# Graph building on one core: the sums in PSUM begin with their first real matmul instead of a one-column clear

**Profile.** The page is one execution under the profiler, slowest core; times in us unless marked ns, Lnnn a source line. Parts: engine busy times, 40 slices in busy tenths (PEclk is TensorE's granted clock), DMA queues, the critical chain, the costliest instruction groups (busy, mean ns, idle before and its releaser), DMA issues.

```text
span 1760.5 us, 46492 instructions
## 1 busy us (share of the span) xinstructions
PE 1555.5 (88%) x13011; PEld 1203.9 (68%) x13012; DVE 923.0 (52%) x3136; ACT 804.4 (46%) x2168; POOL 199.2 (11%) x736
## 2 busy tenths in 40 slices
PE   0677889989888988888866999999999999999997
PEld 0423456656565665666445888888888888888886
DVE  3556789878788887887664222222222222222433
ACT  0357779878788887887654111111111111111000
POOL 1422222222111111111033000000000000000000
PEclk9999999999999999999788999999999999999999
DMA  2000000000000000000013000000000000002002
GB/s 95 1 1 1 1 2 0 1 1 0 1 1 1 1 1 1 1 1 1 1 52 119 22 21 21 19 21 21 21 21 19 19 21 21 21 18 99 22 25 77
DMA packets 29895, 34.85 MB, mean 20 GB/s; under 512 B 2648, under 2 KB 28741, under 8 KB 29672
## 3 DMA queue, kind: packets, MB, share of 16 engines
q1 hardware_dynamic: 29800, 33.88, 5.9%
HBM read 24.12 MB, written 9.75 MB: 19 GB/s over the span
## 4 chain that ended last, share of the span: by engine, by line
PE 77%; DVE 8%; issue 6%; ACT 3%; DVEq 2%; DMA 1%; POOLq 1%; SPq 1%; POOL 0%; ACTq 0%
PE ps L975 40%; PE ps L910 10%; PE ps L400 6%; PE ps L884 5%; PE ps L887 5%; PE ps L890 5%; PE ps L900 4%; PE ps L389 2%; DVE lo_rows L696 1%; DVEq L247 1%; DVE h L710 1%; DMA wgt_raw<-in_edge_weight 1%; DVE key_rows L698 1%; ACT lo_rows L462 1%; ACT wadj L474 1%
## 5 line engine op out<-in xcount | busy, mean ns | idle before, releaser
L975 PE MATMUL ps<-z,adj 128*128 128x256 f16 x6250 | 731.3, 273 | 3.4 <-DVE z L800 2.1
L975 PEld LDWEIGHTS ps<-z,adj 128*128 (+1 forms) x6250 | 609.6, 98 | 90.0 <-issue 4.8
L462 ACT ACTIVATE lo_rows<-lo_rows,scal 128x128 f16<-128x128 f16 x666 | 239.8, 400 | 81.1 <-DVE lo_rows L696 81.0
L884 PE MATMUL ps<-key_rows,lo_rows 128*128 128x400 f16 x666 | 235.0, 353 | 27.3 <-DVE key_rows L698 24.9
L910 PE MATMUL ps<-y,wadjT 128*128 (+1 forms) x1875 | 242.8, 277 | 4.3 <-ACT wadjT L486 2.3
L887 PE MATMUL ps<-key_rows,lo_rows 128*128 128x400 f16 x666 | 235.7, 354 | 2.6 <-ACT lo_rows L462 2.0
L890 PE MATMUL ps<-key_rows,lo_rows 128*128 128x400 f16 x666 | 235.9, 354 | 1.9 <-DVE lo_rows L702 1.0
L696 DVE TENSOR_SCALAR lo_rows<-iota_lo,scal 128x128 f16<-128x128 f16 x666 | 165.7, 249 | 109.7 <-issue 55.5
L910 PEld LDWEIGHTS ps<-y,wadjT 128*128 128x128 f16 x1875 | 182.1, 99 | 53.8 <-ACT wadjT L486 8.9
L363 POOL TENSOR_TENSOR scal<-tab,win_key 128x4 f32 (+1 forms) x666 | 144.9, 219 | 651.2 <-ACT lo_rows L462 273.6
L710 DVE TENSOR_TENSOR h<-ps,h 128x512 f32<-128x512 f32 (+1 forms) x325 | 203.6, 661 | 16.1 <-PE ps L910 15.8
(11 more groups left out here) (117 smaller groups left out, 1111.0 us busy)
## 6 DMA issues: line engine op xcount, KB each, us to landing
base_ring<-base_scratch SPq DMA_DIRECT2D x125, 128.0 KB, 2.0
x_scratch<-h SPq DMA_DIRECT2D x5, 640.0 KB, 2.9
base_scratch<-base_ring SPq DMA_DIRECT2D x25, 128.0 KB, 1.7
h<-x_scratch SPq DMA_DIRECT2D x1, 3200.0 KB, 11.3
h<-in_x SPq DMA_DIRECT2D x1, 3072.0 KB
result<-h SPq DMA_DIRECT2D x4, 640.0 KB
result<-h SPq DMA_DIRECT2D x1, 512.0 KB
w<-in_L_gnn_W SPq DMA_DIRECT2D x1, 256.0 KB, 10.7
```

The source lines that it names most:

```text
L462: nc.scalar.activation(rows[:, q, 1, :], rows[:, q, 0, :], ACT.Copy, scale=scal[:, s, q, 2:3]).then_inc(wh_made[s][q], 1)
L884: nc.tensor.matmul(ps[:, CNT + side, 0:NB * WIN], lo_rows[s][:, q, 0, :], keys, start=False, stop=True, skip_group_check=True)
L975: last = nc.tensor.matmul(ps[:, AGG + j, 0:width], adj[:, it * G + j, b, :], z[:, (1 - parity) * NB + b, half * D:half * D + width], start ...
```

**Timings so far.**

| | before |
|---|---|
| time, median of 3 runs | 1759.55 us (1756.76 to 1764.29) |
| profiled execution: its own time | 1762.26 us |
| profiled execution: span | 1760.5 us |
| granted TensorE clock, mean | 0.965 |
| busy over the span: TensorE, VectorE, ScalarE, GpSimd | 88%, 52%, 46%, 11% |
| busy in 400 to 500 us: TensorE, VectorE, ScalarE | 91.6, 83.2, 84.4 us |
| share of the chain that ended last: L975 (aggregation); L910; L884, L887, L890 (windows); L900 | 40%; 10%; 5% each; 4% |

**Reference program.**

```python
def L0(X, dst, src, weight, W, b):
    h = segment_sum(weight[:, None] * X[src], dst, 3125)
    return h @ W.T + b

def gcn_layer(x0, x):
    agg = segment_sum(x[src], dst, 3125) / maximum(deg, 1)[:, None]
    return (0.1 * x0 + 0.9 * agg) @ W1

def L1(x0):
    out = relu(gcn_layer(x0, x0))
    for _ in range(4):
        out = relu(gcn_layer(x0, out))
    return out

x = layernorm(x + L0(x, dst, src, edge_weight, W0, b0))
x = layernorm(x + L1(x))
```

**Modification.** Before, each window began with two matmuls of one column, one for each bank of the side, which wrote column 400 (just behind the 400 columns in use) with `start=True`; all real matmuls then ran with `start=False`. After, the two are gone. In the step that is always run, the first count matmul and the first weight matmul (high part) of chunk 0 have `start=True`; all others keep `start=False`. The waits for the two copies stay where they are.

```diff
                 pe.wait_ge(cnt_copied, w + 1)
                 pe.wait_ge(wgt_copied, w + 1)
 
-                for bank in (CNT + side, WGT + side):
-                    nc.tensor.matmul(ps[:, bank, NB * WIN:NB * WIN + 1], identh[:], identh[:, 0:1],
-                                     start=True, stop=True, skip_group_check=True)
-
                 def one_step(s, before, this, step):
                     for q in range(Q):
                         keys = key_rows[s][:, q].rearrange("p b j -> p (b j)")
+                        first = step is None and q == 0
                         pe.wait_ge(key_made[s][q], this)
                         nc.tensor.matmul(ps[:, CNT + side, 0:NB * WIN], lo_rows[s][:, q, 0, :], keys,
-                                         start=False, stop=True, skip_group_check=True)
+                                         start=first, stop=True, skip_group_check=True)
                         pe.wait_ge(wh_made[s][q], this)
                         nc.tensor.matmul(ps[:, WGT + side, 0:NB * WIN], lo_rows[s][:, q, 1, :], keys,
-                                         start=False, stop=True, skip_group_check=True)
+                                         start=first, stop=True, skip_group_check=True)
                         pe.wait_ge(wl_made[s][q], this)
                         nc.tensor.matmul(ps[:, WGT + side, 0:NB * WIN], lo_rows[s][:, q, 2, :], keys,
                                          start=False, stop=True, skip_group_check=True).then_inc(rows_used[s][q], 1)
```

**Predicted.** TensorE was taken to mostly set the pace in graph building, roughly 90 to 890 us. (201 - 48) x 0.06 leaves 9.2 us, taken as 8.5: 1759.55 - 8.5 = 1751 us, range 1743 to 1760.

**Outcome.** The kernel needs nearly the same time, 0.31% less.

The changed kernel took 1754.46 us (median of 15 runs, 1750.49 to 1758.37) against 1758.3 us before (15 runs, 1755.67 to 1765.64). The two medians lie 3.8 us apart and the two means 5.5. The ratio is 0.9969, with a 95% interval of 0.9955 to 0.9982: 0.31% faster, or 5.4 us of 1758.3 (3.2 to 7.9), and this is the gain that the rest explains. The median lies in the predicted range, and the gain is about two thirds of the 8.5 us that were forecast.

What follows compares the result with a forecast made beforehand.

Steps and rivals of the forecast that it cites:

- 8.5: Forecast gain in us in the graph-building stage: 9.2 us from (201 - 48) x 0.06, taken somewhat lower.
- 12.1: Most us that could be won in the graph-building stage: 201 windows, each first real matmul starting 0.06 us sooner.
- a clear costs far less than its row says: At each window's beginning, the two removed one-column matmuls cost 0.06 us between starts; their listed 164 ns is latency.
- nothing is added: At each window's first matmul: overwriting 400 columns takes the same length as adding, and both copy waits stay ahead.
- The feared other side: Before each window's first real matmul: weight load and waits expose about 0.1 us, kernel 8 us slower; chance 0.08.
- How many windows pay: Graph-building windows whose saving reaches the end: 201 - 48, at 0.06 us each, leaving 9.2 us.
- The 48: First real matmuls waiting for VectorE's one-hot keys, 0.52 us on average; the removed matmuls were taken as hidden there.
- the last copy (16 times): Waits at window beginnings that the removed matmuls followed, so their 0.06 us a window was still counted as won.

**Why the gain was 5.4 us and not 8.5 or 12.1.**

**The main cause of the measured outcome.** The 402 one-column matmuls took 0.05 us of TensorE's time for each window of 16 nodes, and the end moved by it in little more than the 110 of 201 windows in which TensorE sets the pace. A block has eight windows, at places 0 to 7; the 110 are places 3 to 7 of the 22 blocks in which TensorE also transposes and multiplies. 110 x 0.05 = 5.5 us, and the kernel became 5.4 us faster (3.2 to 7.9). Eight clears in front of just these 110 windows lengthened each of them by 0.20 us in the trace and gave 1773.5 us; eight in front of each of the other 91 windows gave 1758.2 us, still under the kernel before (ratio 0.9981, 0.9966 to 0.9996).

**That a clear costs far less than its row says: right.** The prediction did not count the 164 ns of a row but the distance between starts, 0.06 us a pair read at two decimals, about a tenth too much. The traces give 0.054 between the last transpose and the first real matmul with and without the pair (0.109 and 0.055 us), and windows 0.05 us shorter. The Trainium skill (TensorE: Matmul & The Clock Gate, section "Wait — 56ns, not 53.3ns?") says that matmuls do not start closer together than about 25 ns however few columns they have. The traces agree: with eight clears in a row the starts are 25 ns apart.

**That nothing is added: right.** A matmul that overwrites is as long as one that adds (0.33 us in the rows of both), and with the clears put back and the flag kept the kernel took 1759.4 us, a ratio of 0.9991 (0.9976 to 1.0006) to the kernel before. The feared other side, a weight load laid bare by about 0.1 us in every window, did not come: the load of the first real matmul starts 0.05 us ahead of it, under the last transposes.

**How many windows pay: the step that failed.** The prediction took all windows but 48, 153 of 201, and then took off a little. The 48 were the waits for VectorE's keys in TensorE's row of the first count matmul (line L884). It should have counted the windows in which TensorE is the pace, about 110 to 121.

First, the row was misread. Line L884 stands in every step, and a window can have many steps. In the trace of the kernel before, only 14 of the 48 waits stand right behind a window's clears; the other 34 stand at later steps, where no clear was, as in this one (start us, us, what, idle before and what ended it):

```profile
95.03 0.33 PE L890 MATMUL ps<-key_rows,lo_rows 128*128 128x400 f16 x1
95.70 0.34 PE L884 MATMUL ps<-key_rows,lo_rows 128*128 128x400 f16 x1 [0.34 <-DVE key_rows L698]
```

Second, 22 more windows hid their clears without a listed wait for keys. The prediction held that where the clears waited for the last copy (16 times) they still counted, since they came after it. In fact the keys came later still: all 16 waits are now waits for the keys, and of the 23 windows compared in the blocks that only build windows, 22 kept their length within 0.02 us (the one left opens a block). So the first real matmul followed the clears at once in 201 - 14 - 22 = 165 windows. That 153 is near to 165 is luck: the two errors go opposite ways.

Third, and this is where most of the missing gain went, the prediction looked for waits at the first matmul alone. Of the 165 windows, 44 are those at places 0 and 2 of the 22 blocks, and they did not become shorter (median 0.00 us). There the window's second matmul, the first with weights, can be the one that waits, for rows that ScalarE makes (L462). One window at place 0, its first and second matmul: before, after, and with eight clears put back ahead of it.

```profile
414.99 0.33 PE L884 MATMUL ps<-key_rows,lo_rows 128*128 128x400 f16 x1
415.47 0.34 PE L887 MATMUL ps<-key_rows,lo_rows 128*128 128x400 f16 x1 [0.16 <-ACT lo_rows L462]
```

```profile
410.63 0.33 PE L881 MATMUL ps<-key_rows,lo_rows 128*128 128x400 f16 x1
411.17 0.34 PE L884 MATMUL ps<-key_rows,lo_rows 128*128 128x400 f16 x1 [0.20 <-ACT lo_rows L462]
```

```profile
414.91 0.33 PE L885 MATMUL ps<-key_rows,lo_rows 128*128 128x400 f16 x1
415.25 0.34 PE L888 MATMUL ps<-key_rows,lo_rows 128*128 128x400 f16 x1
```

The two starts are 0.48 us apart before, 0.54 after and 0.34 with eight clears: what the first matmul wins or loses, the second waits more or less. At places 3 to 7 the distance is 0.17 us in every kernel. At place 0 it is over 0.2 in 21 of the 22 windows of the kernel before, at place 2 in 13 (with eight clears ahead, in 4: there they used up the wait). What paces the other windows at place 2 was not isolated.

Of the 14 windows whose wait for keys the row did show, 11 are block starts, at place 1 of every other one of the 22 blocks. The chain of waits of the kernel after the change, at one such start (start us, us, what):

```profile
380.23 1.01 DVE h L710 x2
381.24 1.55 issue
382.79 0.10 DVEq L732
...
382.93 1.84 DVEq L247
...
385.41 0.33 DVE key_rows L698
385.74 0.05 issue
385.79 0.34 PE ps L881
```

VectorE turns its loop (L732), loads the bounds of the block's windows into registers (L247, 1.84 us), and only then makes the keys that TensorE's first matmul at 385.79 us waits for. TensorE on the same stretch (start us, us, what, idle before and what ended it):

```profile
384.83 0.39 PE L897 MATMUL ps<-identh,wadj 128*128 128x128 f16 x4 [2.57 <-issue]
385.79 0.34 PE L881 MATMUL ps<-key_rows,lo_rows 128*128 128x400 f16 x1 [0.56 <-DVE key_rows L698]
```

A clear between these two rows would have cost nothing. Where VectorE does not turn its loop, the window at place 1 may pay its 0.05 us too (median 0.06 us over these 11), 0.6 us in all, too little to be told from the scatter of block starts: 110 windows that pay, or 121 with these.

**Where the gain was not lost.** It was not given back later: the aggregation after 890 us has the same work (L975 busy 731.3 us before, the same line 730.9 after). The granted clock is no part of the mechanism either: in both profiled executions it was 0.965 on average, with 29 stretches at 1.2 GHz that sum to 127 us before and 124 after.

**What to carry to other kernels.**

Price a small instruction by the distance between starts with and without it, not by its duration, and then count only the repetitions in which its engine is the last to be waited for. A wait that ends just ahead of an instruction does not put it on the path: look for the next wait behind it, at the second instruction as well as at the first, which may end later and swallow the saving. A row of waits counts every instruction of its line: see how many stand at the place that changes. Where a kernel works in blocks, read one whole block, its start included, and sort the gain by the place in the block; a quiet middle stretch overstates it.

**What the runs showed of the hardware.**

The register load at a block's start is dear: 1.84 us on VectorE for eight values, 0.23 us each, in every block; 1.92 us on TensorE for eight; 3.57 us on GpSimd for sixteen. TensorE's own load is most of the 2.1 to 2.8 us that it stands idle at a block's start, 51.8 us over 21 such waits from 180 to 800 us, about ten times what the change gained (not all of it need be on the path):

```profile
PE ps L897 <- issue: 51.8, 21, 2.8
```

The Trainium skill (Runtime: NRT & Kernel Launch, section "Instruction fetch mechanics") gives about 200 ns for each register that a load fills, also when it fills many; here, with the values in SBUF, the rows are a little above that.

A one-column matmul with its own 128-column weight load costs 25 to 27 ns of TensorE's stream, although the rows give 163 ns for the matmul and 96 for the load: 0.20 us for eight of them.

Time goes with the granted clock from one execution to the next. Over 59 executions of the five kernels, 0.001 more of the mean clock went with 0.9 us less, as much as a sixth of the whole effect of this change.
